# Starting a strided convolution on the first half of its rows: two parts, two semaphores of band copies

## The chip, the cores and the metric

The kernel runs on one core of a Trainium2 chip. The metric is the device time of one execution in microseconds. All arithmetic is in f32. The engines are PE (TensorE, with its weight loads shown apart as PEld), DVE (VectorE), ACT (ScalarE), POOL (GpSimd) and SP (SyncE, which here only issues DMAs).

## The reference

The input x has 8 images of 32 channels, 128 x 128 pixels. Two residual blocks follow each other:

```
x = x + L0(gn(x))          # 1x1 convolutions, a softmax attention of 32 x 32 per image, a 1x1 convolution
x = x + L1(gn(x))
L1(y): qk   = conv(y, w_qk, 3x3, stride 3, no padding)      # 64 x 42 x 42 per image: q and k
       q, k = each half divided by its L2 norm
       attn = correlation of q (padded by 2) with k over 5 x 5 shifts
       ak   = conv(attn, weight, 3x3), divided by its norm
       kern = weight + ak * temperature                     # a kernel of its own for every image
       relu(conv(y, kern, 3x3, stride 1, padding 1))
```

The change concerns the convolution with stride 3 that makes qk, and the normalised input y on which it works.

## The kernel before

**Layout.** An image lies in SBUF with 128 partitions: 32 channels times the two halves of its rows (h) times even and odd rows (parity), and 32 row pairs in the free dimension. `x1` holds an image after the first block. The normalised y is kept in two tiles per image, `band[slot][0]` and `band[slot][1]`, one for each half of the rows. Each has four blocks of 32 partitions, which hold four consecutive rows for a row pair, so that a 3x3 kernel takes three matmuls. Two of the four blocks are normalised in place ("own" rows, by ACT, or by DVE for a part of the last image); the other two are copies of own rows of the same tile shifted by one row pair, and single rows of the other tile ("halos"). These copies are SBUF to SBUF DMAs which SP issues. Row pairs 0 to 15 are part 0 and 16 to 31 part 1 (`BAND_CUT = 16`); `normalise_band` and `halos` are called for (part, h) in the order (0,0), (0,1), (1,0), (1,1). Ten copies make up an image, and all of them count on one semaphore, `band_halo`.

**Steps.** The program is software-pipelined by image. Step t makes the first block of image t (`make_logits`, `attend`, `apply_rounds`), the qk part and kernel of image k = t-1 (`strided_conv`, `turn`, `correlate`, `correlate_weight`, `place_kernel`), and the last convolution of image c = t-2 (`conv_units`, taken in single units by `fill(n)` between the other things). So image 0's strided convolution is in step 1 and image 7's in step 8, and no step but 2 to 9 has last convolutions. Every engine runs its own list of steps in a fixed order and meets the others at semaphores.

**Around the change.** On ACT a step ends with `normalise_band` (0,0) of image t, `spread_kernel` of image k (which lets the last convolution of that image start), and `normalise_band` (0,1); the next step begins with (1,0) and (1,1) of the same image. SP issues the copies after each of these, between stores and loads. On PE `strided_conv` waits in `await_band` for all ten copies and then issues 12 matmuls: two runs u (11 and 10 output rows of 42 columns, into two PSUM banks), three taps kw, and two halves h that use different columns of the array (output partitions 0 to 63 and 64 to 127). It is placed after five units of the last convolution of image c. In steps 0 and 1, which have no such units, `idle(n)` issues n matmuls of 512 columns, whose result nobody reads, in their stead. In the last image part 1 is made differently: DVE and ACT write two of the blocks themselves (lines 868 and 1084), and SP copies only two (lines 405 and 407).

Of the kernel before, what the change touches and what calls it, by code (L numbers as in the profile page):

```python
# [28 lines left out]
ACT = mybir.ActivationFunctionType  # L29
AX = mybir.AxisListType  # L30

B, C, H, W = 8, 32, 128, 128
# [3 lines left out]
HALVES, PARITIES = 2, 2  # L36
PAIRS = H // (HALVES * PARITIES)
# [6 lines left out]
Q2 = (H - K) // 3 + 1  # L44
# [19 lines left out]
RUNS = (((0, QH // 2 + 1, 1), (2, QH // 2, 0)), ((0, QH // 2 + 1, 0), (1, QH // 2, 1)))  # L64
# [12 lines left out]
BAND_CUT = 16  # L77
# [14 lines left out]
def build(nc, x, consts, weights, out):  # L92
# [4 lines left out]
    with ExitStack() as ctx:  # L97
# [6 lines left out]
        def sem(name):  # L104
            return ctx.enter_context(nc.semaphore(name))
# [8 lines left out]
        x1 = [sb(f"x1_{s}", [P, PAIRS, W]) for s in range(3)]  # L114
        band = [[sb(f"band{s}{h}", [P, PAIRS, PADW]) for h in range(2)] for s in range(2)]
# [19 lines left out]
        rstd = [sb(f"rstd{i}", [P, 1]) for i in range(2)]  # L135
# [5 lines left out]
        neg_mr = sb("neg_mr", [P, 1])  # L141
# [4 lines left out]
        part = sb("part", [P, 2, PIECES])  # L146
# [23 lines left out]
        w_qk = weight("qk").rearrange("p (u k o) -> p u k o", u=4, k=3)  # L170
# [9 lines left out]
        wide = ps("wide", [P, 4, BANK])  # L180
# [51 lines left out]
        y_rstd = sem("y_rstd")  # L232
        y_neg = sem("y_neg")
        band_own = [sem(f"band_own{h}") for h in range(HALVES)]
        band_halo = sem("band_halo")
        band_copied = [sem(f"band_copied{h}") for h in range(HALVES)]
        qk_bank = sem("qk_bank")
        qk_out = sem("qk_out")
# [36 lines left out]
        def per(b, n, k):  # L275

            return b * n + k
# [43 lines left out]
        def _(sp):  # L321
# [22 lines left out]
            def halos(t, slot, order):  # L344


                b0, b1 = band[slot]
                g, m = PAIRS - 1, BAND_CUT
                copies = {
                    (0, 0): ((b0[64:96, 1:m + 1], b0[32:64, 0:m]), (b0[96:128, 0:m - 1], b0[0:32, 1:m])),  # L350
                    (0, 1): ((b1[0:32, 1:m + 1], b1[96:128, 0:m]), (b1[32:64, 0:m - 1], b1[64:96, 1:m]),
                             (b0[96:128, g:PAIRS], b1[64:96, 0:1])),
                    (1, 0): ((b0[64:96, m + 1:PAIRS], b0[32:64, m:g]), (b0[96:128, m - 1:g], b0[0:32, m:PAIRS]),
                             (b1[0:32, 0:1], b0[32:64, g:PAIRS])),
                    (1, 1): ((b1[0:32, m + 1:PAIRS], b1[96:128, m:g]), (b1[32:64, m - 1:g], b1[64:96, m:PAIRS])),
                }
                for part, h in order:
                    sp.wait_ge(band_own[h], per(t, 2, part + 1))
                    for dst, src in copies[part, h]:
                        sp.dma_start(dst, src).then_inc(band_halo, 16)  # L360

            def q_halos(t):

# [34 lines left out]
            def step(t, slot, conv=True, kern=True, first=True, ahead=True):  # L398
                k, c = t - 1, t - 2
                if kern and first:  # L400
                    halos(k, 1 - slot, ((1, 0), (1, 1)))
                elif kern:
                    b0, b1 = band[1 - slot]
                    sp.wait_ge(band_own[1], per(k, 2, 2))
                    sp.dma_start(b1[32:64, BAND_CUT - 1:PAIRS - 1], b1[64:96, BAND_CUT:PAIRS]).then_inc(band_halo, 16)
                    sp.wait_ge(band_own[0], per(k, 2, 2))
                    sp.dma_start(b0[96:128, BAND_CUT - 1:PAIRS - 1], b0[0:32, BAND_CUT:PAIRS]).then_inc(band_halo, 16)
                if conv:
                    store(c, 0)
                    if first:  # L410
                        store(c, 1)
                if kern:
                    q_halos(k)
                    shift_k(k)
                if conv and not first:
                    store(c, 1)
                if t + 2 < B:
                    sp.wait_ge(apply_bank, per(t, CHUNKS, CHUNKS))
                    load(t + 2, slot)
                if conv:  # L420
                    store(c, 2)
                if first:
                    halos(t, slot, ((0, 0),))
                if conv:
                    store(c, 3)
                if first:
                    halos(t, slot, ((0, 1),))
                if not (first or kern):
                    for s in range(3):
                        for n in range(STORES):  # L430
                            ends = 64 if s == (B - 1) % 3 and n == STORES - 1 else 0
                            sp.wait_ge(stored[s][n], 64 * ((B - s + 2) // 3) + ends)
# [3 lines left out]

        @block.tensor
        def _(pe):
            def await_band(b):

                if b < B - 1:
                    pe.wait_ge(band_halo, per(b, 160, 160))
                else:
                    pe.wait_ge(band_halo, per(b, 160, 112))
                    for h in range(HALVES):
                        pe.wait_ge(band_own[h], per(b, 2, 2))
                        pe.wait_ge(band_copied[h], 1)

            def conv_units(b, slot):

                for c in range(CHUNKS):
                    for kw in range(K):
                        if c == 0 and kw == 0:
                            pe.wait_ge(conv_w_ready, per(b, 2, 2))
                            await_band(b)
                        if kw == 0:
                            pe.wait_ge(y_out, per(b, CHUNKS, c + 1))
                        for h in range(HALVES):
                            mm = nc.tensor.matmul(  # L459
                                conv_ps[64 * h:64 * h + 64, c % CONV_BANKS, :], conv_w[slot][:, h, kw, :],  # L460
                                band[slot][h][:, PPC * c:PPC * (c + 1), kw:kw + W],
                                start=(kw == 0), stop=(kw == K - 1))
                        if kw == K - 1:
                            mm.then_inc(conv_bank, 1)
                        yield
# [48 lines left out]
                        if j == 3:  # L514
                            mm.then_inc(logit_bank, 1)

            def strided_conv(b, slot, runs=(0, 1)):

                if 0 in runs:
                    await_band(b)  # L520
                for u in runs:
                    for kw in range(3):
                        for h in range(HALVES):
                            g0, n, _ = RUNS[h][u]
                            mm = nc.tensor.matmul(  # L525
                                wide[64 * h:64 * h + 64, u, 0:n * Q2], w_qk[:, 2 * h + u, kw, :],
                                band[slot][h][:, g0:g0 + 3 * (n - 1) + 1:3, 1 + kw:1 + kw + 3 * (Q2 - 1) + 1:3],
                                start=(kw == 0), stop=(kw == 2))
                    mm.then_inc(qk_bank, 1)

            def turn(b, banks, rows):

# [62 lines left out]
            def step(t, slot, conv=True, kern=True, first=True, ahead=True):  # L595
                k, c = t - 1, t - 2
# [36 lines left out]
                def idle(n):  # L633

                    if not conv and first:
                        for _ in range(n):
                            nc.tensor.matmul(conv_ps[:, 0, :], ident, const_sb[:, 0:BANK], start=True, stop=True)  # L637
# [17 lines left out]
                    nc.tensor.matmul(ps_max, const("ones", 1), gmx[:], start=True, stop=True  # L655
                                     ).then_inc(max_spread, 1)
                fill(5)
                idle(7)
                if kern:
                    if first:  # L660
                        pe.wait_ge(logit_out, per(t, CHUNKS, CHUNKS))
# [346 lines left out]
        def _(act):  # L1008
# [6 lines left out]
            def normalise_band(b, slot, pieces):  # L1015

                act.wait_ge(x1_out, per(b, CHUNKS, CHUNKS))
                act.wait_ge(y_neg, per(b, 1, 1))
                for part, h in pieces:
                    g0, g1, read = ((0, BAND_CUT, BAND_CUT // PPC + 1), (BAND_CUT, PAIRS, CHUNKS))[part]  # L1020
                    if b >= 2:
                        act.wait_ge(conv_bank, per(b - 2, CHUNKS, read))
                    own_rows = slice(64 * h, 64 * h + 64)
                    A.activation(band[slot][h][own_rows, g0:g1, 1:1 + W], x1[b % 3][own_rows, g0:g1], ACT.Identity,  # L1024
                                 bias=neg_mr[own_rows], scale=rstd[1][own_rows]).then_inc(band_own[h], 1)

# [49 lines left out]
            def step(t, slot, conv=True, kern=True, first=True, ahead=True):  # L1076
# [1 line left out]
                if kern:  # L1078
                    normalise_band(k, 1 - slot, ((1, 0), (1, 1)) if first else ((1, 0),))
                if kern and not first:  # L1080
                    for dst, rows in ((band[1 - slot][0][64:96, BAND_CUT + 1:PAIRS, 1:1 + W],
                                       x1[k % 3][32:64, BAND_CUT:PAIRS - 1]),
                                      (band[1 - slot][1][0:32, 0:1, 1:1 + W], x1[k % 3][32:64, PAIRS - 1:PAIRS])):
                        ins = A.activation(dst, rows, ACT.Identity, bias=neg_mr[32:64], scale=rstd[1][32:64])
                    ins.then_inc(band_copied[0], 1)
                if first:

                    act.wait_ge(max_ready, per(t, 1, 1))
# [146 lines left out]
```

## Time and profile before

| | us |
|---|---|
| median of 3 runs (lowest to highest) | 459.37 (458.05 to 460.53) |
| the profiled execution, its own time | 460.61 |
| its span from first to last instruction | 458.8 |
| PE busy in the span | 433.1 (94%) |
| DVE busy | 288.4 (63%) |
| ACT busy | 209.9 (46%) |
| mean granted TensorE clock | 0.981 of 2.4 GHz |

The terms of the prediction are read from the profiled execution, whose own time is 460.61 us: the span and 1.81 us around it. An f32 matmul shows as two records in the profile, each with its weight load, so the 12 matmuls of one strided convolution are 24 records. The two halves h run side by side; 24 records are therefore 12 pairs of passes.

### The profile page before, as it was taken

The numbers are of one execution on the slowest core, as the hardware profiler recorded it, in microseconds if no ns is written. First come the engines' busy times: TensorE is split into PE (matmuls) and PEld (weight loads), VectorE is DVE, ScalarE is ACT, GpSimd is POOL, SyncE is SP. The second block draws the span as 40 slices with busy tenths as digits, with TensorE's granted clock in tenths as the row PEclk, the third lists the DMA queues.
The fourth block names the chain that finished last, engine by engine and source line by source line (L and its number), as shares of the span: only waits on it lengthen the run. The fifth ranks groups of instructions, "written<-read, shape, count | busy, mean of one in ns | idle before, by whom it ended". The sixth has DMA issues, their size and how long they took to land.

```text
span 458.8 us, 8424 instructions
## 1 busy us (share of the span) xinstructions
PE 433.1 (94%) x3380; PEld 184.4 (40%) x3380; DVE 288.4 (63%) x708; ACT 209.9 (46%) x418; POOL 25.2 (5%) x37
## 2 busy tenths in 40 slices
PE   5798989899999999999999999999999999699996
PEld 2243334362446225622562345334443435135431
DVE  6788782738775795679576958686849245601321
ACT  1052671637563555375358544654555463422100
POOL 1000000100010001000000001000100000000000
PEclk9997998899999999999999999999999999989999
DMA  8900880388329952896269815981248322814244
GB/s 221 247 1 1 186 182 2 92 173 193 83 82 225 203 124 83 170 221 160 63 150 216 194 46 137 222 199 48 81 92 196 83 80 54 197 30 125 54 113 110
DMA packets 54183, 58.96 MB, mean 129 GB/s; under 512 B 6416, under 2 KB 43712, under 8 KB 53120
## 3 DMA queue, kind: packets, MB, share of 16 engines
q1 hardware_dynamic: 53856, 58.30, 54.3%
q8 instruction: 26, 0.43, 0.4%
q10 hardware_dynamic: 288, 0.13, 0.1%
q14 instruction: 13, 0.11, 0.1%
HBM read 17.95 MB, written 16.78 MB: 76 GB/s over the span
## 4 chain that ended last, share of the span: by engine, by line
PE 79%; DVE 6%; DMA 5%; ACT 4%; SPq 3%; issue 1%; POOL 0%; ACTq 0%; DVEq 0%; POOLq 0%
PE conv_ps L459 35%; PE wide L525 13%; PE wide L578 7%; PE mats L545 7%; PE wide L511 3%; DMA band<-band 2%; PE mats L551 2%; PE mats L562 2%; PE wide L535 2%; PE conv_ps L637 2%; ACT band L1024 1%; DMA qk<-qk 1%; ACT raw L1092 1%; DMA xin<-x 1%; PE mats L481 1%
## 5 line engine op out<-in xcount | busy, mean ns | idle before, releaser
L459 PE MATMUL conv_ps<-band,conv_w 128*64 128x512 f32 x768 | 182.5, 603 | 0.1
L753 DVE SCALAR_TENSOR_TENSOR x<-conv_ps,x 128x512 f32<-128x512 f32 x64 | 44.0, 687 | 62.8 <-PE conv_ps L459 62.1
L459 PEld LDWEIGHTS conv_ps<-band,conv_w 128*64 128x64 f32 x768 | 47.9, 135 | 86.7 <-issue 77.6
L1092 ACT ACTIVATE raw<-raw,neg_max 128x512 f32<-128x512 f32 x64 | 45.5, 711 | 54.9 <-DVE neg_max L927 50.0
L1024 ACT ACTIVATE band<-x,neg_mr,rstd 64x2048 f32<-64x2048 f32 x30 | 62.9, 2097 | 16.0 <-issue 8.8
L525 PE MATMUL wide<-band,weight_sb 128*64 128x462 f32 (+1 forms) x192 | 59.6, 778 | 6.4 <-DMA band<-band 6.4
L1108 ACT ACTIVATE x<-wide,mean_x 128x512 f32<-128x512 f32 x64 | 39.0, 688 | 31.6 <-PE wide L578 31.5
L861 DVE TENSOR_SCALAR_CACHE_REDUCE raw<-wide 128x512 f32<-128x512 f32 x64 | 40.4, 687 | 8.0 <-PE wide L511 7.8
L893 DVE BATCH_NORM_STATS2 bn<-x 128x6 f32<-128x512 f32 x64 | 39.7, 681 | 3.7 <-ACT x L1108 3.2
L780 DVE BATCH_NORM_STATS2 bn<-xin 128x6 f32<-128x512 f32 x64 | 39.2, 675 | 2.6 <-DMA xin<-x 2.6
L912 DVE STREAM_TRANSPOSE raw<-raw 128x1024 f32<-128x1024 f32 x32 | 39.5, 1234 | 0.1
L578 PE MATMUL wide<-xin,apply_w 64*32 64x512 f32 x512 | 35.4, 668 | 0.8 <-ACT x L1108 0.4
L637 PE MATMUL conv_ps<-const_sb 128*128 128x512 f32 x74 | 34.9, 607 | 0.0
L525 PEld LDWEIGHTS wide<-band,weight_sb 128*64 128x64 f32 x192 | 15.2, 150 | 47.4 <-issue 47.4
L545 PEld LDWEIGHTS mats<-kT,qT 128*128 128x128 f32 x224 | 30.7, 190 | 6.3 <-issue 4.6
L545 PE MATMUL mats<-kT,qT 128*128 128x160 f32 x224 | 32.5, 302 | 0.0
L1046 ACT COPY qk<-wide 128x168 f32<-128x168 f32 (+1 forms) x48 | 10.5, 292 | 45.8 <-PE wide L525 45.8
L1141 POOL TENSOR_TENSOR rstd<-vareps,half_power 128x1 f32<-128x1 f32 x16 | 8.8, 549 | 312.5 <-DVE vareps L769 312.5
L797 DVE TENSOR_SCALAR xin<-xin,mean_x,rstd 128x1024 f32<-128x1024 f32 x32 | 24.8, 809 | 0.3
L511 PE MATMUL wide<-xin,weight_sb 32*32 32x512 f32 x512 | 20.7, 599 | 1.6 <-DVE xin L797 1.6
L637 PEld LDWEIGHTS conv_ps<-const_sb 128*128 128x128 f32 x74 | 13.0, 190 | 17.4 <-issue 17.4
L1118 ACT ACTIVATE corr_sb<-mats,qk_scale 128x160 f32<-128x160 f32 x8 | 3.2, 394 | 36.3 <-PE mats L551 36.3
(98 smaller groups left out, 338.2 us busy)
## 6 DMA issues: line engine op xcount, KB each, us to landing
out<-x SPq DMA_DIRECT2D x124, 128.0 KB, 2.4
xin<-x SPq DMA_DIRECT2D x28, 512.0 KB, 8.6
band<-band SPq DMA_DIRECT2D x32, 260.0 KB, 3.7
band<-band SPq DMA_DIRECT2D x30, 243.8 KB, 3.6
kT<-kT SPq DMA_DIRECT2D x16, 196.0 KB
kT<-kT_ends SPq DMA_DIRECT2D x16, 196.0 KB
xin<-x SPq DMA_DIRECT2D x8, 192.0 KB, 4.4
weight_sb<-weights SPq DMA_DIRECT2D x1, 816.5 KB, 7.9
```

Of the source, the lines that this page charges most:

```text
L459: mm = nc.tensor.matmul(conv_ps[64 * h:64 * h + 64, c % CONV_BANKS, :], conv_w[slot][:, h, kw, :], band[slot][h][:, PPC * c:PPC * (c + 1), ...
L525: mm = nc.tensor.matmul(wide[64 * h:64 * h + 64, u, 0:n * Q2], w_qk[:, 2 * h + u, kw, :], band[slot][h][:, g0:g0 + 3 * (n - 1) + 1:3, 1 + ...
L545: nc.tensor.matmul(ps_corr, qT[:, h, hl:hl + 4, :], kT[:, :, h, hl, :], start=(n == 0), stop=(n == len(CORR_STEPS) - 1))
L578: mm = nc.tensor.matmul(wide[p0:p0 + C, 2 * (m % 2) + s, :], apply_w[64 * s:64 * s + 64, C * h:C * (h + 1)], rows[64 * s:64 * s + 64, 2 * ...
L637: nc.tensor.matmul(conv_ps[:, 0, :], ident, const_sb[:, 0:BANK], start=True, stop=True)
L753: V.scalar_tensor_tensor(y, conv_ps[:, c % CONV_BANKS, :].rearrange("p (g w) -> p g w", w=W), 0.0, y, ALU.max, ALU.add).then_inc(y_out, 1)
L780: ins = V.bn_stats(bn[0][:, c, :], xin[slot][:, c, :])
L861: V.tensor_scalar(raw[:, 1 + n // 2, BANK * (n % 2):BANK * (n % 2) + BANK], wide[:, n % 4, :], 0.0, None, ALU.add, ALU.max, accum_out=mx[: ...
L893: ins = V.bn_stats(bn[1][:, n, :], x1[t % 3][:, PPC * n:PPC * (n + 1), :])
L912: V.transpose(logits[:, n].rearrange("p i (gh o) -> p gh i o", o=IC), raw[:, n + 1].rearrange("p (h g w) -> p g h w", h=HALVES, w=2 * IC)) ...
L1024: A.activation(band[slot][h][own_rows, g0:g1, 1:1 + W], x1[b % 3][own_rows, g0:g1], ACT.Identity, bias=neg_mr[own_rows], scale=rstd[1][own ...
L1092: A.activation(logits[:, n, i], logits[:, n, i], ACT.Exp, bias=neg_max[:, i:i + 1], accum_out=part[:, i, n:n + 1]).then_inc(exp_done, 1)
```

## The change

`band_halo` becomes two semaphores, one for each part of the rows. `strided_conv` waits for part 0 (its own rows and five copies), computes output rows 0 to 4 of both runs from it, then waits for part 1 and computes the others: 24 matmuls, of 210 columns in the first part, and of 252 (run 0) and 210 (run 1) in the second. One copy, the single row `b1[0:32, 0:1]`, is no longer a DMA of part 1: ACT writes it ahead of `normalise_band` (0,0) for every image (for the last image ACT wrote it before too, in step 8). In step 1, `idle(7)` ahead of the strided convolution becomes `idle(2)`. `conv_units` waits for both parts, and for the own rows.

```diff
-        band_halo = sem("band_halo")
+        band_halo = [sem(f"band_halo{part}") for part in range(2)]
...
-                    (1, 0): ((b0[64:96, m + 1:PAIRS], b0[32:64, m:g]), (b0[96:128, m - 1:g], b0[0:32, m:PAIRS]),
-                             (b1[0:32, 0:1], b0[32:64, g:PAIRS])),
+                    (1, 0): ((b0[64:96, m + 1:PAIRS], b0[32:64, m:g]), (b0[96:128, m - 1:g], b0[0:32, m:PAIRS])),
...
-                        sp.dma_start(dst, src).then_inc(band_halo, 16)
+                        sp.dma_start(dst, src).then_inc(band_halo[part], 16)
...
-            def await_band(b):
-
-                if b < B - 1:
-                    pe.wait_ge(band_halo, per(b, 160, 160))
+            def await_band(b, part):
+
+                for h in range(HALVES):
+                    pe.wait_ge(band_own[h], per(b, 2, part + 1))
+                if part == 0:
+                    pe.wait_ge(band_halo[0], per(b, 80, 80))
+                elif b < B - 1:
+                    pe.wait_ge(band_halo[1], per(b, 64, 64))
                 else:
-                    pe.wait_ge(band_halo, per(b, 160, 112))
+                    pe.wait_ge(band_halo[1], per(b, 64, 32))
                     for h in range(HALVES):
-                        pe.wait_ge(band_own[h], per(b, 2, 2))
                         pe.wait_ge(band_copied[h], 1)
...
-                            await_band(b)
+                            await_band(b, 0)
+                            await_band(b, 1)
...
-            def strided_conv(b, slot, runs=(0, 1)):
-
-                if 0 in runs:
-                    await_band(b)
-                for u in runs:
-                    for kw in range(3):
-                        for h in range(HALVES):
-                            g0, n, _ = RUNS[h][u]
-                            mm = nc.tensor.matmul(
-                                wide[64 * h:64 * h + 64, u, 0:n * Q2], w_qk[:, 2 * h + u, kw, :],
-                                band[slot][h][:, g0:g0 + 3 * (n - 1) + 1:3, 1 + kw:1 + kw + 3 * (Q2 - 1) + 1:3],
-                                start=(kw == 0), stop=(kw == 2))
-                    mm.then_inc(qk_bank, 1)
+            def strided_conv(b, slot):
+
+
+                await_band(b, 0)
+                if True:
+                    cuts = (0, BAND_CUT // 3, None)
+                else:
+                    await_band(b, 1)
+                    cuts = (0, None)
+                for part in range(len(cuts) - 1):
+                    if part:
+                        await_band(b, 1)
+                    for u in range(2):
+                        for kw in range(3):
+                            for h in range(HALVES):
+                                g0, n, _ = RUNS[h][u]
+                                a, e = cuts[part], cuts[part + 1] or n
+                                mm = nc.tensor.matmul(
+                                    wide[64 * h:64 * h + 64, u, a * Q2:e * Q2], w_qk[:, 2 * h + u, kw, :],
+                                    band[slot][h][:, g0 + 3 * a:g0 + 3 * (e - 1) + 1:3,
+                                                  1 + kw:1 + kw + 3 * (Q2 - 1) + 1:3],
+                                    start=(kw == 0), stop=(kw == 2))
+                        if part == len(cuts) - 2:
+                            mm.then_inc(qk_bank, 1)
...
-                idle(7)
+                idle(2 if kern else 7)
...
+                    if (part, h) == (0, 0):
+                        A.activation(band[slot][1][0:32, 0:1, 1:1 + W], x1[b % 3][32:64, PAIRS - 1:PAIRS],
+                                     ACT.Identity, bias=neg_mr[32:64], scale=rstd[1][32:64])
                     A.activation(band[slot][h][own_rows, g0:g1, 1:1 + W], x1[b % 3][own_rows, g0:g1], ACT.Identity,
                                  bias=neg_mr[own_rows], scale=rstd[1][own_rows]).then_inc(band_own[h], 1)
...
-                    for dst, rows in ((band[1 - slot][0][64:96, BAND_CUT + 1:PAIRS, 1:1 + W],
-                                       x1[k % 3][32:64, BAND_CUT:PAIRS - 1]),
-                                      (band[1 - slot][1][0:32, 0:1, 1:1 + W], x1[k % 3][32:64, PAIRS - 1:PAIRS])):
-                        ins = A.activation(dst, rows, ACT.Identity, bias=neg_mr[32:64], scale=rstd[1][32:64])
-                    ins.then_inc(band_copied[0], 1)
+                    A.activation(band[1 - slot][0][64:96, BAND_CUT + 1:PAIRS, 1:1 + W],
+                                 x1[k % 3][32:64, BAND_CUT:PAIRS - 1], ACT.Identity,
+                                 bias=neg_mr[32:64], scale=rstd[1][32:64]).then_inc(band_copied[0], 1)
```

## Rows read from the trace of the kernel before

**Rows 1.** The page: the chain that ended last, by engine and by line.
```profile
PE 79%; DVE 6%; DMA 5%; ACT 4%; SPq 3%; issue 1%; POOL 0%; ACTq 0%; DVEq 0%; POOLq 0%
```

**Rows 2.** Waits of PE: total us, times, longest us.
```profile
PE wide L525 <- DMA band<-band: 6.4, 2, 4.3
```

**Rows 3.** Windows: each engine's busy time in a stretch, granted clock, DMA share, GB/s.
```profile
213.32:220.44 7.12, 7.12 (x31) 1.81 (x28) 6.43 (x12) 2.46 (x9) 0.00 (x0) 1.00 0.30 74
68.88:76.86 7.98, 7.98 (x31) 2.70 (x33) 1.64 (x4) 0.67 (x3) 0.00 (x0) 0.79 0.00 0
401.47:409.36 7.89, 7.89 (x26) 2.58 (x28) 0.00 (x0) 0.67 (x3) 0.00 (x0) 0.83 0.16 40
```

**Rows 4.** Timeline of PE in step 1: start, us, engine, line.
```profile
60.54 6.28 PE L637 MATMUL conv_ps<-const_sb 128*128 128x512 f32 x14
```

**Rows 5.** The chain in step 1, in order of time.
```profile
62.11 6.64 DMA band<-band
...
68.88 7.97 PE wide L525 x24
```

**Rows 6.** DMAs issued from 56.3 to 58.2 us: count, KB each, median us to landing.
```profile
band<-band SPq DMA_DIRECT2D x1, 260.0 KB, 5.9
...
band<-band SPq DMA_DIRECT2D x1, 16.2 KB, 6.2
```

**Rows 7.** Timeline in step 1: SP, ACT and DVE.
```profile
57.59 5.11 SPq L360 DMA_DIRECT2D band<-band  x6
66.56 0.19 ACT L1092 ACTIVATION_READ_ACCUMULATOR raw<-raw,neg_max 128x1 f32 x1
79.07 0.16 DVE L944 COPY sums<-cols 128x2 f32<-128x2 f32 x1 [8.48 <-PE cols L666]
```

**Rows 8.** Timeline around step 8: PE, DVE and ACT.
```profile
389.22 7.95 PE L459 MATMUL conv_ps<-band,conv_w 128*64 128x512 f32 x36
394.62 2.27 DVE L868 TENSOR_SCALAR band<-x,mean,rstd 32x1920 f32<-32x1920 f32 x1
393.41 2.49 ACT L1084 ACTIVATE band<-x,neg_mr,rstd 32x1920 f32<-32x1920 f32 x2
```

**Rows 9.** The chain in step 8.
```profile
395.58 0.69 SPq L360
...
397.49 3.88 DMA band<-band
```

**Rows 10.** DMAs issued from 395.5 to 396.3 us.
```profile
band<-band SPq DMA_DIRECT2D x1, 16.2 KB, 3.2
```

**Rows 11.** Timeline of PEld: loads of one pass each, step 4 and step 8.
```profile
213.16 0.14 PEld L525 LDWEIGHTS wide<-band,weight_sb 128*64 128x64 f32 x2 [0.29 <-issue]
...
216.88 0.15 PEld L525 LDWEIGHTS wide<-band,weight_sb 128*64 128x64 f32 x2 [0.47 <-issue]
...
220.27 1.84 PEld L562 LDWEIGHTS mats<-raw 128*64 128x64 f32 x60 [0.41 <-issue]
...
402.27 0.26 PEld L525 LDWEIGHTS wide<-band,weight_sb 128*64 128x64 f32 x2 [0.51 <-issue]
403.04 0.26 PEld L525 LDWEIGHTS wide<-band,weight_sb 128*64 128x64 f32 x2 [0.51 <-issue]
```

**Rows 12.** The chain in step 5: short matmuls behind the strided convolution.
```profile
268.47 1.86 PE mats L562 x64
```

**Rows 13.** Timeline of ACT and PE at the ends of steps 1 and 3.
```profile
102.64 0.91 ACT L1034 COPY conv_w<-mats 32x96 f32<-32x96 f32 x4
...
197.02 0.91 ACT L1034 COPY conv_w<-mats 32x96 f32<-32x96 f32 x4 [0.62 <-PE mats L497]
...
103.59 2.80 PE L459 MATMUL conv_ps<-band,conv_w 128*64 128x512 f32 x12
```

**Rows 14.** Groups of instructions by line and shape: busy us, mean ns, idle before.
```profile
L1084 ACT ACTIVATE band<-x,neg_mr,rstd 32x128 f32<-32x128 f32 x1 | 0.5, 493 | 0.0
```

**Rows 15.** Timeline of SP, step 4: copies of part 0's last and part 1.
```profile
201.50 6.29 SPq L360 DMA_DIRECT2D band<-band  x8
```

More of the change, by code:

```diff
@@ L404, in step @@
                     sp.wait_ge(band_own[1], per(k, 2, 2))
-                    sp.dma_start(b1[32:64, BAND_CUT - 1:PAIRS - 1], b1[64:96, BAND_CUT:PAIRS]).then_inc(band_halo, 16)
+                    sp.dma_start(b1[32:64, BAND_CUT - 1:PAIRS - 1], b1[64:96, BAND_CUT:PAIRS]).then_inc(band_halo[1], 16)
                     sp.wait_ge(band_own[0], per(k, 2, 2))
-                    sp.dma_start(b0[96:128, BAND_CUT - 1:PAIRS - 1], b0[0:32, BAND_CUT:PAIRS]).then_inc(band_halo, 16)
+                    sp.dma_start(b0[96:128, BAND_CUT - 1:PAIRS - 1], b0[0:32, BAND_CUT:PAIRS]).then_inc(band_halo[1], 16)
                 if conv:
```

## The prediction

> **What bounds the kernel now.** I read the page's chain first, then PE's waits, then the steps in which the waits lie. The chain is PE's for 79% of the span [rows 1], so a microsecond put into or taken out of PE's list on the way counts nearly in full, unless another engine has no slack behind it. PE's longest kind of wait is the strided convolution's for the band copies, 6.4 us in all, and in only two places, of 4.3 and 2.1 us [rows 2]. The reader is to see that these two are the pipeline's ends: in step 1 the convolution of image 0 starts at 68.88, when the last copy has landed [rows 5], and in step 8 that of image 7 starts at about 401.47 behind such a copy [rows 3, 9]. Between them, in steps 2 to 7, there is no wait: in step 4 SP begins the last eight issues at 201.50 and is done 6.29 us later, at 207.8 [rows 15]; with 3.2 to 3.9 us to land [rows 9, 10] the copies are there at 211.7 at the latest, and PE comes at 213.16 [rows 11]. So the change can gain in steps 1 and 8 alone, and what it costs can be paid in all eight.
>
> **What a strided convolution costs.** In step 4 it takes 7.12 us at a granted clock of 1.00 [rows 3]: 12 pairs of passes, six of 462 columns from 213.16 to 216.88 and six of 420 from there to 220.27 [rows 11], 0.620 and 0.565 us a pair. That is 1.342 and 1.345 ns per column, so nearly all of it goes by columns: the line through the two leaves 15 ns per pair at a count of zero, less than the reading of the starts is good for. After the two waits it takes 7.97 and 7.89 us, and the mean granted clock is 0.79 and 0.83 [rows 3, 5]. The clock, at its upper level of 2.4 GHz before, falls to 1.2 GHz for a part of it: pairs of 462 columns there start 0.77 us apart (402.27 to 403.04 [rows 11]), 1.667 ns per column. So one wait costs 0.77 to 0.85 us more than itself, and a strided convolution wholly at the low level would take 12 x 441 x 1.667 ns = 8.82 us.
>
> **The parts after the change.** Part 0 has 12 pairs of 210 columns, 12 x 210 x 1.342 ns = 3.38 us; part 1 has six of 252 and six of 210, 3.72 us. The columns stay the same in number.
>
> **Step 1.** *When part 0 can start.* The last of its five copies is the single row of 16.2 KB behind (0,1), the first of the six issues that start at 57.59 [rows 7]; such a copy takes 6.2 us to land there [rows 6], so it lands at 63.8. ACT's new operation ahead of (0,0) moves all this: the same shape took 0.49 us in the last image [rows 14], and ACT's band pieces follow each other directly, so 64.3. PE must be free: `idle(7)` runs 6.28 us from 60.54 [rows 4], 0.90 each, and `idle(2)` ends at 62.3. It would have hidden the gain, ending at 66.8; so the cut is a needed part of the change. Part 0 then runs from 64.3 to 67.7. *When part 1 can start.* The last copy was issued at 62.11 and landed 6.64 us later [rows 5]. One DMA less ahead of it saves an issue, but the issues of (1,1) wait for ACT's last piece, which is 0.49 later; I take 62.3 and the same 6.64, so 68.9 (the transfers are one small row fewer). PE waits again, about 1.2 us. *The end.* 68.9 + 3.72 = 72.6 at the high clock, instead of 76.85. Of the clock's 0.85 us I charge half, 0.4, as what falls on part 0 only shortens the second wait: 73.0, a gain of 3.8. Bounds: 4.2 without loss; with part 1 at 1.667 ns (4.62 us) and also the attention matmuls behind it, 1.86 us [rows 12], at half speed, the end is 75.4, a gain of 1.45. *What is late next:* the exponentials that the attention needs end at 66.75, and DVE sits idle 8.48 us until 79.07 [rows 7], so nothing there holds back a shift of 4 us, and the steps that follow are ordered relative to PE.
>
> **Step 8.** PE is free at 389.22 + 7.95 = 397.17 [rows 8]. Part 0's last copy, again the single row, is issued at 395.58 [rows 9] and takes 3.2 us [rows 10]: 398.78. The last of part 1 lands at 397.49 + 3.88 = 401.37 [rows 9], and DVE's and ACT's pieces of the last image are written by 396.9 and 395.9 [rows 8]. Part 0 needs 3.38 us or more, so part 1 is there when it ends and there is no second wait. Start 398.87 with the 0.1 that lay behind the landing before; with the 7.89 us that this convolution took [rows 3] it ends at 406.76 instead of 409.36: 2.6 gained. Bounds: at 7.12 us, 3.4; wholly at the low clock (8.82 us) and with the copy as slow as the 3.88 us of the large ones, 1.0.
>
> **What is paid.** *Twice the instructions:* 8 x 12 = 96 more pairs of passes. Below: nothing. Above: the 15 ns left by the line above, 1.4 us in all. I take 5 ns, 0.5 us, near the lower end, as the 32 short pairs of 64 columns behind the strided convolution take 1.86 us [rows 12], 58 ns each with their loads, and 512 columns take 2.80 us for six pairs [rows 13], 467 ns each, which is 58 ns per 64 columns: nothing fixed shows in an eightfold range. *Weight loads:* 192 more, in twos of 0.14 to 0.15 us [rows 11]. Cover: the pass before, 0.28 us or longer. The page "TensorE: Matmul & The Clock Gate" of the Trainium skill (Part 3: Packing small matmuls, "What overlaps and what doesn't") says that a weight load overlaps a running matmul only when their row groups differ; here every matmul uses all 128 rows, so by that rule each new load would lie bare (third rival). The trace disagrees: pairs of 58 ns hold two loads whose spans are longer than that. *ACT's new operation* lies ahead of `spread_kernel` at the end of steps 0 to 7. At the end of step 3 ACT has waited 0.62 us there for PE's transposes [rows 13], more than 0.49, so it is covered in the like steps 2 to 7. At the end of step 1 it has not waited: it copies the weights until 103.55, and PE starts on them at 103.59 [rows 13]. There 0.45 us are paid (nothing to 0.49). *The added waits* of PE are for copies long landed by then; the second one stands between two parts of 3.4 us, with the next part's loads queued behind it.
>
> **The sum**, against the profiled execution's own 460.61 us: 3.8 + 2.6 - 0.5 - 0.45 = 5.45 gained, 455.2. The median of the runs is 1.24 below that execution, at 459.37; taken from it, 454.0, which I predict. Best ends together: 4.2 + 3.4 = 7.6, 451.8. Worst ends together: 1.45 + 1.0 - 1.4 - 0.5 = 0.55, 458.8.
>
> **Rivals.** *First: the clock takes the gain back.* PE now waits 1.9 us and 1.2 us in step 1 with five matmuls fewer, and the low clock holds over part 1 and the attention: 1.45 there, 1.65 in step 8 (8.82 us instead of 7.89), less 0.95, is 2.15: 457.2. For it: both waits of before were followed by a low clock. Against it: about 0.8 us was all they cost, and the strided pairs lose only a quarter at the low level. *Second: part 0 is not there earlier.* If the copies in flight share the engines so that all land near the end, both gains shrink to a few tenths, and with the costs it is 459: no change. For it: in step 1 all copies take about 6 us. Against it: they take 5.9 to 6.3 from their own issue [rows 6], so the earlier ones land earlier. *Third, the other side: bare weight loads.* In the strided convolution a pass half as long may not cover its loads. 96 pairs x 0.145 us = 13.9: 454.0 + 13.9 = 467.9, slower. It decides from 61 ns bare per pair, where it eats the 5.9 us that the rest gains. Against it stand the 58 ns pairs.
>
> **How the numbers follow.** Forecast 0.73, first rival 0.14 (half of it within 0.5%), second 0.06, third 0.07. 0.5% is 2.3 us, about what a measurement of this kernel can tell from no change. Faster by more: 0.73 + 0.07 = 0.80; within: 0.07 + 0.06 = 0.13; slower: 0.07. The range runs from the best ends, 451.8, over the first rival to 457.6; above it lie the second and third, and a part of the first's worst ends.
>
> **What would show it.** Step 1: strided matmuls of part 0 from 64.3, a wait of 1 us or so, part 1 from 68.9, its end near 73. Step 8: start 2.6 us earlier relative to the unit before it, no second wait. Steps 2 to 7: the strided convolution at 7.1 to 7.3 us, no wait. End of step 1: ACT's weight copies some 0.45 us later relative to the transposes. The prediction is wrong if the strided convolution of the steady steps takes over 7.7 us, if the clock stays low into the attention of step 1, or if part 0's row lands with part 1's copies.

## The result, and the profile after

| | before | after |
|---|---|---|
| median of 4 runs each, us | 458.71 (456.30 to 460.53) | 451.97 (451.45 to 452.44) |
| ratio of the runs, 95% interval | | 0.9856 [0.9807, 0.9905] |
| the profiled execution, its own time (span), us | 460.61 (458.8) | 451.93 (450.1) |

The ratio is 6.6 us of gain, between 4.4 and 8.9; a second set of runs (`after_again`, below) gave 0.989 [0.9862, 0.9917], 5.0 us, between 3.8 and 6.3. Predicted were 5.45 us of gain and 454.0 us.

The waits of PE after the change (total us, times, longest us):

```profile
PE wide L537 <- DMA band<-band: 3.0, 3, 2.1
...
PE conv_ps L462 <- ACT conv_w L1051: 0.6, 1, 0.6
```

The strided convolution (now line 537) waits 3.0 us for copies instead of 6.4 [rows 2], in three places, and a wait of 0.6 us for ACT's copy of the kernel's weights is new. Step 1, timeline of PE (start, us, and in brackets the idle time before):

```profile
60.09 1.98 PE L651 MATMUL conv_ps<-const_sb 128*128 128x512 f32 x4
62.31 3.62 PE L537 MATMUL wide<-band,weight_sb 128*64 128x210 f32 x24 [0.23 <-DMA band<-band]
66.59 3.95 PE L537 MATMUL wide<-band,weight_sb 128*64 128x252 f32 x24 [0.66 <-DMA band<-band]
```

Part 0 starts when its copies have landed, 0.2 us behind the two idle matmuls, and part 1 at 66.59; the convolution ends at 70.54, where it ended at 76.85 [rows 5]. Step 8, the chain that ended last:

```profile
389.81 0.59 SPq L359
390.41 0.04 issue
390.45 3.16 DMA band<-band
393.61 0.14 issue
393.74 7.38 PE wide L537 x48
```

It is the single row of part 0, the third issue behind (0,1), that PE waits for here, and no longer the last copy of part 1 [rows 9]. The steady steps: first the chain in step 4, then windows of step 2 and of step 8 (each engine's busy time, granted clock, DMA share, GB/s):

```profile
207.91 7.16 PE wide L537 x46
```
```profile
111.70:118.86 7.16, 7.16 (x56) 3.65 (x53) 6.43 (x12) 2.46 (x9) 0.00 (x0) 1.00 0.30 73
```
```profile
393.74:401.12 7.38, 7.38 (x50) 4.48 (x52) 0.00 (x0) 0.67 (x3) 0.00 (x0) 1.00 0.44 112
```

7.16 us instead of 7.12 [rows 3] for twice the matmuls. In step 8 the clock of this execution stayed at the upper level behind a wait of 2.1 us.

Where the 8.7 us between the two profiled spans lie, worked out from the starts of the same instructions:

| from | to | before | after | difference |
|---|---|---|---|---|
| span's start | end of strided convolution, step 1 | 76.85 | 70.54 | -6.31 |
| there | first matmul of the last convolution, step 2 | 26.74 | 27.75 | +1.01 |
| there | last units of step 7 | 285.63 | 285.41 | -0.22 |
| there | end of strided convolution, step 8 | 20.14 | 17.42 | -2.72 |
| there | span's end | 49.44 | 48.98 | -0.46 |

Not all of the 6.31 us is the change's. Before step 1 both kernels have the same PE matmuls, but in step 0 the granted clock of the apply matmuls was 0.56 in the profiled execution before and 1.00 in that after (windows, columns as above):

```profile
40.11:46.57 6.46, 6.46 (x65) 1.29 (x65) 5.62 (x9) 3.53 (x6) 0.31 (x1) 0.56 0.01 3
```
```profile
40.55:45.30 4.75, 4.14 (x65) 0.94 (x65) 4.29 (x8) 3.50 (x6) 0.39 (x1) 1.00 0.01 3
```

The loads of image 2, which wait for these matmuls, were issued at 46.72 before and at 45.42 after, first in this fence, then in the next (timeline of SP):

```profile
46.72 1.79 SPq L326 DMA_DIRECT2D xin<-x  x4
54.29 8.41 SPq L360 DMA_DIRECT2D band<-band  x10
```
```profile
45.42 1.79 SPq L326 DMA_DIRECT2D xin<-x  x4
54.35 7.96 SPq L359 DMA_DIRECT2D band<-band  x9
```

Those 1.3 us come back in step 1, as the section on when copies land shows. The +1.01 is 0.59 us of the new wait and 0.40 of apply matmuls of image 1, 6.31 us instead of 5.91.

### The profile page after: what moved, and what is told of

The parts are those of the page before. It is cut to its first block, busy times and chain, and to the rows that moved or that the text cites. A ratio compares the mean times of both kernels' runs of the same rounds, so it can differ in the third digit from the quotient of the medians.

```text
span 450.1 us, 8826 instructions
## 1 busy us (share of the span) xinstructions
PE 427.7 (95%) x3562; PEld 197.4 (44%) x3562; DVE 288.1 (64%) x708; ACT 213.2 (47%) x425; POOL 25.1 (6%) x37
## 4 chain that ended last, share of the span: by engine, by line
PE 83%; DVE 7%; ACT 5%; DMA 2%; issue 1%; SPq 1%; POOL 0%; ACTq 0%; POOLq 0%
PE conv_ps L462 36%; PE wide L537 12%; PE mats L559 7%; PE wide L592 6%; PE wide L514 3%; PE mats L576 3%; PE wide L549 2%; ACT band L1041 2%; PE mats L565 2%; PE conv_ps L477 2%; DMA band<-band 2%; PE conv_ps L651 2%; ACT raw L1107 1%; PE mats L484 1%; DVE x L767 1%
## 5 line engine op out<-in xcount | busy, mean ns | idle before, releaser
L537 PE MATMUL wide<-band,weight_sb 128*64 128x210 f32 (+1 forms) x384 | 58.9, 468 | 3.0 <-DMA band<-band 3.0
L537 PEld LDWEIGHTS wide<-band,weight_sb 128*64 128x64 f32 x384 | 29.7, 143 | 33.4 <-issue 17.4
L592 PE MATMUL wide<-xin,apply_w 64*32 64x512 f32 x512 | 33.9, 642 | 1.2 <-ACT x L1123 0.5
L651 PE MATMUL conv_ps<-const_sb 128*128 128x512 f32 x64 | 30.6, 609 | 0.0
L651 PEld LDWEIGHTS conv_ps<-const_sb 128*128 128x128 f32 x64 | 11.1, 190 | 15.0 <-issue 14.9
```

The costliest lines, as they stand in the source:

```text
L537: mm = nc.tensor.matmul(wide[64 * h:64 * h + 64, u, a * Q2:e * Q2], w_qk[:, 2 * h + u, kw, :], band[slot][h][:, g0 + 3 * a:g0 + 3 * (e - 1 ...
L592: mm = nc.tensor.matmul(wide[p0:p0 + C, 2 * (m % 2) + s, :], apply_w[64 * s:64 * s + 64, C * h:C * (h + 1)], rows[64 * s:64 * s + 64, 2 * ...
```

## The experiments

They ran in three sets of four kernels, each set beside runs of the kernel before (medians 457.81, 458.29 and 458.02 us). The first set has `after_again`, `idle7`, `unsplit` and `split_ends`, the second `before_idle2`, `row_later`, `copies_first` and `row_copies`, the third the others. Ratios are to the kernel before of the same set.

### The changed kernel again, and the change without its parts

> The changed kernel once more, beside the variants. Theory W (the gain is the two waits, 3.8 to 5.9 us in step 1 and 2.7 in step 8, and the rest costs nothing): 451.5 to 452.5 us, and in its profile the strided convolution of step 1 ends about 19 us after neg_mr is written, as it did (51.46 to 70.54). Theory C (a good part of the measured 6.7 us is that step 0 of the profiled execution of before fell into the low clock and that of the changed kernel did not, so that image 2's loads and with them the copies came earlier): the profiles of the changed kernel differ by a us or more in step 1 when step 0's apply matmuls run at the low clock.

Measured: 452.22 us (451.59 to 454.11), ratio 0.989 [0.9862, 0.9917]. Its profiled execution had loads of image 2 at 45.76 and these parts in step 1:

```profile
63.00 3.60 PE L537 MATMUL wide<-band,weight_sb 128*64 128x210 f32 x24 [1.52 <-DMA band<-band]
67.38 3.95 PE L537 MATMUL wide<-band,weight_sb 128*64 128x252 f32 x24 [0.78 <-DMA band<-band]
```

Part 0 starts 17.24 us behind the loads' issue (16.89 in the first execution), part 1 21.62 (21.17). The copies' own issue began 0.6 us earlier than there, at 53.75, and they landed 0.7 later. Step 8, whose wait was the same 2.1 us, ran 7.99 us here, at a mean granted clock of 0.79, where it ran 7.38 at 1.00. So the clock behind a wait of 2.1 us was one or the other from execution to execution.

`idle7`:

```diff
-                idle(2 if kern else 7)
+                idle(7)
```

> The changed kernel with seven matmuls that nobody reads in step 1, as before, instead of two. Theory W: they end at about 66.4 us, by then both parts have landed, so the split is worth nothing in step 1; the strided convolution ends at 73.6 instead of 70.5, and the time is 455.0 (+3.0). Rival (the copies, not these matmuls, hold part 0 back, as they did by the prediction): no more than +1.

Measured: 453.81 us (452.81 to 454.78), 0.991 [0.9884, 0.9936]; 1.6 more than the changed kernel beside it. PE goes from the idle matmuls into the 24 matmuls without a wait:

```profile
59.57 6.28 PE L651 MATMUL conv_ps<-const_sb 128*128 128x512 f32 x14
65.78 7.37 PE L537 MATMUL wide<-band,weight_sb 128*64 128x210 f32 x48
```

The convolution ends at 73.15, 1.8 us later than in `after_again` (71.33). The direction is theory W's; the size is half, largely because I had set the end of the changed kernel at 70.5, that of its most favourable execution. The two matmuls instead of seven are worth 1.6 to 1.8 us; the intervals of the two ratios overlap, and the 1.8 us of the traces is the surer figure.

That the split is then worth nothing in step 1, which theory W and the prediction both had, is not what the runs show. The whole convolution of `unsplit` below, with two idle matmuls and loads issued 0.17 us later, waits for the last copy and ends at 75.37. Here both parts have landed when PE gets to them, all 24 matmuls run at a granted clock of 1.00, and the end is 2.2 us earlier. In all, the median of `idle7` is 4.0 us below that of the kernel before (2.9 to 5.3 by the interval), where the whole change beside it has 5.6.

`unsplit`:

```diff
-                if True:
+                if False:
                     cuts = (0, BAND_CUT // 3, None)
```

> The changed kernel with the strided convolution whole again behind both parts (12 matmuls); two semaphores, ACT's row and two idle matmuls stay. Theory W: in step 1 PE waits 4.4 us for the last copy, until 66.5, and then runs at the low clock for a part, 7.1 to 8.0 us, to 74 or 74.5 (+3.5 to +4); in step 8 it starts when the last copy lands, about 396.3, and ends at 404 (+2.5 to +3): 458 to 459 us, no better than the kernel before. Theory C: 454 to 455, the splitting itself being worth 3 us at most.

Measured: 460.02 us (458.52 to 462.12), 1.0054 [1.0035, 1.0073]: slower than the kernel before, and 7.8 us slower than the changed one beside it. Step 1 and step 8:

```profile
67.47 7.90 PE L537 MATMUL wide<-band,weight_sb 128*64 128x462 f32 x24 [5.75 <-DMA band<-band]
...
399.68 8.33 PE L537 MATMUL wide<-band,weight_sb 128*64 128x462 f32 x24 [4.49 <-DMA band<-band]
```

Both waits are back, longer, and with them the low clock (0.69 on average in the 8.33 us). Theory W stands: without the split nothing of the gain is left. Of the 2.2 us between this median and that of the kernel before, 457.81, the trace shows the new wait for ACT's weight copies (0.6 us) and 0.4 us more for the convolution of step 8; where the rest lies is not shown, as the profiled execution, at 458.86 us, is one of the fastest of the twelve.

`before_idle2`, the kernel before with one edit:

```diff
-                idle(7)
+                idle(2 if kern else 7)
```

> The kernel before with one edit alone: two matmuls that nobody reads in step 1 instead of seven. Theory W (only the split can use the time that the cut sets free, since the whole convolution waits for the last copy): PE waits 4.5 to 6 us in step 1 instead of 2.1, the convolution starts when it did, after the last landing, and runs at the low clock in part: the same as before or up to 2.5 us slower. Rival (the cut alone is worth something): 1 to 4 us faster.

Measured: 458.60 us (456.67 to 460.07), 1.0003 [0.9979, 1.0026]: no difference. PE waits 5.77 us in step 1 and the convolution takes 8.16 us at a mean granted clock of 0.75. The cut of the idle matmuls alone is worth nothing that this measurement can tell (the interval reaches some 1 us either way), and 1.6 to 1.8 us with the split.

### What the twofold instructions cost

`split_ends` (split in images 0 and 7 only) and `quarters` (each part cut once more):

```diff
-                if True:
+                if b in (0, B - 1):
                     cuts = (0, BAND_CUT // 3, None)
```
```diff
-                    cuts = (0, BAND_CUT // 3, None)
+                    cuts = (0, 2, BAND_CUT // 3, 8, None)
...
-                    if part:
+                    if cuts[part] == BAND_CUT // 3:
                         await_band(b, 1)
```

> The changed kernel with the split only in images 0 and 7, where PE waits; the six between are whole again, 72 pairs of passes fewer. Theory W (a pass has no cost but its columns, and its loads are hidden): 452.0 as the changed kernel, within 0.4. Rival (15 ns for a pair more, the upper bound of the prediction): 1.1 faster. Rival (bare weight loads, 145 ns a pair): 10 us faster.

> The changed kernel with each part cut once more, 48 matmuls of 84 or 126 columns an image, with the same two waits. By the profiles of the whole and the halved convolution (7.12 and 7.16 us) 12 more pairs of passes cost 0.04 us. Theory W (a fixed 3 ns a pair, loads hidden at any length): 24 pairs more cost 0.08 us, 7.24 us an image in the steady steps, 452.6 in all (+0.6). Rival 1 (two loads of 0.145 us are a floor under the pair; 84 columns would take 0.113): 18 pairs lose 0.03 each, 7.75 us, +4.5. Rival 2 (the 19 ns a pair that the 1.4 us between the medians of the changed kernel and of the split in images 0 and 7 alone would mean): 7.6 us, +3.6.

Measured: `split_ends` 450.84 us (450.20 to 452.48), 0.9857 [0.9831, 0.9883], 1.4 less than the changed kernel beside it; `quarters` 452.04 (451.38 to 453.76), 0.9884 [0.9853, 0.9914], the changed kernel's time. The profiles are sharper than these medians. The chain in step 4, `split_ends` and then `quarters`:

```profile
208.71 7.12 PE wide L537 x24
```
```profile
209.05 7.23 PE wide L537 x94
```

Other steady steps of `quarters` show 7.22. So 7.12, 7.16 and 7.22 us for 12, 24 and 48 pairs of passes: 3.3 and 2.5 ns for a pair more. Rivals 1 and 2 of `quarters` and the bare loads are out: pairs of 84 columns, worth 0.113 us, are shorter than their two loads' 0.145 us, and still hardly anything is lost. By its median `split_ends` missed theory W's 452.0 within 0.4 and came near the rival of 15 ns a pair; the traces decide against that rival. The 1.4 us are not the pairs': the profiled execution of `split_ends`, 452.25 us, is no faster than that of `after_again`, 451.94, and the pair of runs below has the other sign. What they are stays open.

### What is still to be had

`row_later` moves ACT's row, `copies_first` moves the last image's copies ahead of image 5's last stores, `row_copies` does both:

```diff
-                    if (part, h) == (0, 0):
+                    if (part, h) == (0, 0 if b == B - 1 else 1):
```
```diff
                     sp.dma_start(b0[96:128, BAND_CUT - 1:PAIRS - 1], b0[0:32, BAND_CUT:PAIRS]).then_inc(band_halo[1], 16)
+                    store(c - 1, 3)
...
-                if conv:
+                if first and not ahead:
+                    sp.wait_ge(y_out, CONV_BANKS + per(c, CHUNKS, CHUNKS))
+                elif conv:
                     store(c, 3)
                 if first:
                     halos(t, slot, ((0, 1),))
```

> The changed kernel with ACT's row of 32x128 written ahead of (0,1) instead of (0,0), but in the last image, so that it no longer stands between the end of the first block and the copying of the kernel's weights. Theory W: PE's wait of 0.59 us in step 2 for these weights is gone (0 to 0.1 left), and no other step changes: 0.5 faster than the changed kernel. Rival (the copies of step 1, issued from ACT's pieces, are what counts): (0,0) comes 0.5 earlier, part 0 of step 1 starts 0.5 earlier too, 1 us in all.

Measured: 452.18 us (449.67 to 453.34), 0.985 [0.9812, 0.9888], the changed kernel's time by the runs. The wait did go: in the timeline of PE the last convolution of step 2 follows the matmuls before it.

```profile
97.13 1.14 PE L514 MATMUL wide<-xin,weight_sb 32*32 32x512 f32 x32
98.35 2.80 PE L462 MATMUL conv_ps<-band,conv_w 128*64 128x512 f32 x12
```

That saves the 0.59 us, which the spread of the runs, 3.7 us, does not show. Against the rival, (0,0) came earlier and part 0 did not (63.96, 17.12 us behind loads at 46.84). But this edit could not decide on it: part 0's last copies wait for (0,1), and (0,1) ends 4.72 us after ACT's first piece with the row ahead of (0,0) (51.72 to 56.44 in the changed kernel) and with the row behind it (52.30 to 57.02 here).

> The changed kernel with the last image's three copies of (0,1) and both of part 1 issued ahead of image 5's last four stores. Theory W (what part 0 of step 8 waits for is SP's order, not the transfer): the wait of 2.1 us goes to 0.3 or less, the second part does not wait, and the strided convolution ends 2 us earlier: 2.0 faster than the changed kernel. Rival (the copies share the engines with the stores and with each other, or part 1 becomes the wait): 0 to 1 faster.

Measured: 449.49 us (448.09 to 451.55), 0.9803 [0.9768, 0.9838], 2.7 less than `row_later` in the same set and 2.5 to 2.7 less than the changed kernel's two medians. PE goes on without a wait:

```profile
383.56 7.95 PE L465 MATMUL conv_ps<-band,conv_w 128*64 128x512 f32 x36
391.53 7.38 PE L540 MATMUL wide<-band,weight_sb 128*64 128x210 f32 x48
```

So what was left of the wait in step 8 was mostly SP's order: four stores stood ahead of the copies. Counted from the start of the last units, SP is done with the row's issue 1.7 us earlier (5.64 us instead of 7.38), and the row lands 2.8 us after its issue instead of 3.2. The stores lose nothing by it: from the end of the convolution to the span's end are 48.99 us, as in the changed kernel (48.98).

> Both of these edits together: if they are in different steps and independent, the sum, 2.5 faster than the changed kernel, 449 to 450 us.

Measured: 449.26 us (448.88 to 450.75), 0.9801 [0.9767, 0.9834].

> The changed kernel with ACT's row moved and the last image's copies ahead of the stores, once more, to stand beside the next: 449.3, as it did, within 0.5.

> The same with the split in images 0 and 7 only, 72 pairs of passes fewer in the six steady steps. Theory W (0.04 us an image, as in the profiles): 0.2 faster than the run beside it, which this measurement cannot tell. Rival (19 ns a pair): 1.4 faster.

Measured, beside each other: `row_copies_again` 448.70 us (447.57 to 450.41), 0.9798 [0.9767, 0.9828]; `best` 449.36 (447.58 to 451.23), 0.9818 [0.9784, 0.9852]. `row_copies_again` is 0.6 below the 449.3 that was expected, just outside the 0.5 given. With 72 pairs fewer the median is 0.7 higher here and was 1.4 lower above: neither is the pairs' work. `row_copies` beats both kernels; its ratios are 9.1 and 9.3 us against the one before.

### When copies land in step 1

`load_late` issues image 2's loads behind the copies:

```diff
                     halos(k, 1 - slot, ((1, 0), (1, 1)))
+                    if t == 1:
+                        sp.wait_ge(apply_bank, CHUNKS)
+                        load(2, 0)
...
-                if t + 2 < B:
+                if 0 < t < B - 2:
```

> The changed kernel with the four loads of image 2 issued behind all nine copies of image 0 in step 1 instead of ahead of them in step 0. Theory L (in step 1 the copies land when the 2 MB of these loads ahead of them and they themselves have been moved, about 17 and 21 us after the loads' issue, and not a fixed time after their own issue): the copies land 3 to 4 us after their issue as in step 8, part 0 starts when the idle matmuls end, at 62, part 1 follows without a wait or nearly so, and the strided convolution ends at 69 to 69.5 instead of 70.5 to 71.3. Image 2 then arrives at 72 and DVE's statistics of it hold up the attention, so that the whole is slower by 3 to 6 us. Rival (the copies' own size, or the two matmuls fewer, set the landing): they land 4.5 to 6 us after their issue as now.

Measured: 461.54 us (461.11 to 462.09), 1.0084 [1.0051, 1.0117]. First the DMAs issued from 53.9 to 58.2 us in `load_late`, then those from 53.7 to 58.0 in `after_again` (count, KB each, median us to landing):

```profile
band<-band SPq DMA_DIRECT2D x2, 260.0 KB, 3.3
band<-band SPq DMA_DIRECT2D x2, 243.8 KB, 3.9
band<-band SPq DMA_DIRECT2D x1, 16.2 KB, 3.8
```
```profile
band<-band SPq DMA_DIRECT2D x3, 243.8 KB, 5.8
band<-band SPq DMA_DIRECT2D x2, 260.0 KB, 5.4
band<-band SPq DMA_DIRECT2D x1, 16.2 KB, 5.8
```

Without the loads ahead of them part 0's copies land 2 us faster, and PE goes into part 0 without a wait, at 61.71. Part 1 did not follow as expected: the loads, now right behind, share the engines with the last two copies (6.3 us for the slower), which land later, and part 1 starts at 67.37. Image 2 arrives at 75.9 and not at 72, DVE waits 11.89 us for it, and the whole is 9.3 us above the changed kernel's 452.22 of the first set instead of 3 to 6. Theory L holds for the copies that have no load beside them; for the whole kernel the order of before is the better one.

Across the nine profiled executions with the split, the early loads and two idle matmuls (in `idle7` PE is not free in time), the loads are issued between 45.42 and 46.84 us, and part 0 starts 16.8 to 17.2 us behind them, part 1 21.1 to 21.6. The copies' own first issue came 8.93 us behind the loads in the first execution of the changed kernel, 7.99 in `after_again` and 7.58 in `row_later`; part 0 started 16.89, 17.24 and 17.12 behind them. The last copy, in the chains of the first execution and of `after_again` (start of its issue, us to landing):

```profile
61.25 5.20 DMA band<-band
```
```profile
60.66 6.59 DMA band<-band
```

It is issued 15.83 us behind the loads in the one and 14.90 in the other, and lands at 21.0 and 21.5: the later issue has the shorter way. Within these 0.9 to 1.4 us the copies' own issue does not move the landing. The two profiled executions without ACT's row, `before` and `before_idle2`, start their convolution 22.16 and 21.72 us behind the loads, so the row did not make the last landing later; why it comes somewhat earlier in the changed kernel, which has one copy of 16.2 KB less, is not shown.

## Why the prediction was right, point by point

*What bounds the kernel.* Right: the gain is in steps 1 and 8, and steps 2 to 7 took 285.4 us instead of 285.6.

*Step 1.* Forecast: part 0 from 64.3, part 1 from 68.9, the end at 73.0, a gain of 3.8. Measured in the profiled execution: 62.31, 66.59, 70.54, 6.3. The step that failed is the landing of the copies, which I counted from their own issue and moved by ACT's 0.49 us. The runs show that it goes by image 2's loads ahead: without them part 0's copies land 2 us faster (`load_late`), and with them both parts start at a nearly fixed time behind the loads' issue. Of the 2.3 us that part 1 came too early by the forecast, 1.3 are the loads' earlier issue, behind step 0's clock, which is chance; the other 1.0 is the failed step (0.8 by the median of the nine, 21.4 behind the loads, where the forecast had 22.2). `row_later`, whose loads came at 46.84 as late as before, shows the forecast nearly as it stood: 63.96, 68.38 and an end of 72.33. The second error is the clock's 0.4: after the two short waits both parts ran at a granted clock of 1.00. They take 3.62 and 3.95 us, 7.57 together, where the same 24 matmuls in one go take 7.37 to 7.38 (`idle7`, and step 8 above), so the stop between them costs 0.2.

*The cut of the idle matmuls* as a needed part: this failed too. That `idle(7)` would have hidden the gain is refuted by `idle7`, whose split convolution ends 2.2 us before the whole one of `unsplit` in step 1; the cut adds 1.6 to 1.8 us to the split, and nothing that can be told alone (`before_idle2`). That five matmuls left out would cool PE down did not count: the first rival fell, as the strided convolution of step 1 ran at the upper clock. The low clock came later in that step, under the apply matmuls of image 1 (6.31 us instead of 5.91). The kept traces do not put that down to the cut: in the timelines these matmuls take from 4.7 (`unsplit`) to 6.6 us (`split_ends`) with two idle matmuls, and with seven 6.0 (the kernel before) and 5.8 (`idle7`).

*Step 8.* Forecast 2.6, measured 2.72, and there was no second wait; but two misses cancel in this number. The start came 10.04 us behind the last units' start instead of 12.25, where the forecast had 9.65: the four stores ahead took 2.23 us of SP, not 1.84 as in the kernel before. And the convolution took 7.38 us at the upper clock, not the 7.89 of the forecast. The execution of `after_again` did pay the low clock there, 7.99 us, and gained 2.1.

*Twice the instructions.* Forecast 0.5 (0 to 1.4), measured 8 x 0.04 = 0.3 us. The third rival, bare weight loads, falls with it. The page "TensorE: Matmul & The Clock Gate" of the Trainium skill (Part 3: Packing small matmuls, "What overlaps and what doesn't") lets a load overlap only a matmul of other row groups; this case's traces do not agree, as twice and four times as many loads of the same 128 rows cost 2.5 to 3.3 ns a pair.

*ACT's row.* Forecast 0.45 at the end of step 1, measured 0.59; in the other steps its cover held (no wait for ACT's weight copies but that one).

*The second rival* (part 0 not there earlier) fell: part 0 starts 4.3 us ahead of part 1 in step 1.

*The sum* of 5.45 lies within both intervals (4.4 to 8.9, 3.8 to 6.3), but not every term of it held: in step 1 the landing and the clock were both set too high. The median, 451.97, is 2.0 below the forecast and within the range, near its lower end; two thirds of a microsecond of that is the median of before, 458.71 in the longer set of runs and 459.37 in the three that were shown.

## What to carry to other kernels

Split a consumer at the boundary at which its inputs arrive, and look at the same time at what was put in front of it to fill the wait: here the split behind all seven idle matmuls was worth 4.0 us, their cut alone nothing that could be told, and the cut with the split 1.6 to 1.8 us more. Before splitting, read the cost of one more instruction from instructions of different lengths in the same trace; if the time goes through zero with the length, the split is nearly free, as it was here. And count a DMA's landing from the queue of bytes ahead of it where the engines are full, not from its own issue, and read what SP does ahead of the issue: the last 2 us were mostly in the order of four stores.

## What the runs showed of the hardware that had not been expected

- A pair of f32 passes costs little but its columns (2.5 to 3.3 ns) down to 84 of them: 7.12, 7.16 and 7.22 us for 12, 24 and 48 pairs over the same 5292 columns, also where the two weight loads (0.145 us) are longer than the pass (0.113 us).
- The moving operand read with a step of three elements takes 1.34 ns a column at the upper clock and 1.667 at the lower (0.77 us for 462 columns from 402.27 to 403.04 in the kernel before, granted clock 0.50): the lower clock costs such a matmul only a quarter.
- With the DMA engines full (a busy share of 1.01 by the profile from 48 to 66 us in the first execution), the copies of step 1 let part 0 start 16.8 to 17.2 us and part 1 21.1 to 21.6 us behind the issue of the 2 MB ahead of them, in nine executions, though their own first issue varied from 7.5 to 8.9 us behind it.
- Behind the same wait of 2.1 us the mean granted clock was 1.00 in one execution and 0.79 in another, 0.6 us of difference. This and step 0's clock (0.56 or 1.00) move the time of one kernel by a microsecond or two; what decides between them stays open.
